# GpSimd's powers and layer-norm factor of groups 6 and 7 ahead of three remainders, and VectorE's group-7 steps ahead of its additions, in a two-layer graph network on eight cores

**Profile.** The page is one execution under the profiler, slowest core; times in us unless marked ns, Lnnn a source line. Parts: engine busy times, 40 slices in busy tenths (PEclk is TensorE's granted clock), DMA queues, the critical chain, the costliest instruction groups (busy, mean ns, idle before and its releaser), DMA issues.

```text
span 388.3 us, 7439 instructions; the slowest of 8 cores (383.3 to 388.3 us)
## 1 busy us (share of the span) xinstructions
PE 343.7 (88%) x2634; PEld 329.9 (85%) x2634; DVE 206.4 (53%) x387; ACT 106.9 (28%) x232; POOL 91.3 (24%) x98
## 2 busy tenths in 40 slices
PE   0066766999997999999999999999899999999996
PEld 0065666999987999999999999999799998988885
DVE  0346843694664458448454424122444687887734
ACT  0276554231530000000000000006003575787640
POOL 1021002102302200120303012000735566667220
PEclk9996577899997899999999999999999999999999
DMA  5999999999999899999999975533668061240001
GB/s 157 320 314 323 333 328 336 320 344 327 328 334 332 291 295 281 322 351 277 312 342 341 342 268 164 208 108 130 208 186 293 3 213 43 71 164 2 0 2 56
DMA packets 14869, 90.93 MB, mean 234 GB/s; under 512 B 1776, under 2 KB 2800, under 8 KB 4976
## 3 DMA queue, kind: packets, MB, share of 16 engines
q1 hardware_dynamic: 14832, 90.45, 70.7%
HBM read 89.92 MB, written 0.52 MB: 233 GB/s over the span
## 4 chain that ended last, share of the span: by engine, by line
PE 76%; DMA 14%; DVE 4%; ACT 3%; issue 2%; SPq 1%; DVEq 0%; ACTq 0%
PE ps L760 55%; DMA tiles<-adj 9%; PE ps L884 4%; PE ps L934 3%; PE ps L932 3%; PE ps L933 3%; DMA more_tiles<-adj 3%; DMA xs<-x 2%; PE ps L841 1%; PE ps L751 1%; ACT xs L671 1%; PE ps L801 1%; DVE rsum L502 1%; DVE xsum L490 1%; PE ps L871 1%
## 5 line engine op out<-in xcount | busy, mean ns | idle before, releaser
L760 PE MATMUL ps<-U,tiles 128*128 128x129 f32 (+1 forms) x1696 | 199.9, 279 | 5.0 <-DVE U L557 2.2
L760 PEld LDWEIGHTS ps<-U,tiles 128*128 128x128 f32 x1696 | 196.5, 195 | 6.1 <-issue 5.8
L704 ACT ACTIVATE hi<-tiles 128x1024 fp32r<-128x1024 f32 x16 | 16.6, 1051 | 157.1 <-PE ps L760 147.0
L573 DVE TENSOR_TENSOR acc<-acc,ps 128x258 f32<-128x258 f32 x56 | 23.2, 422 | 62.9 <-PE ps L760 62.7
L422 POOL TENSOR_TENSOR power<-degree,half_neg 128x4 f32<-128x4 f32 x8 | 8.1, 1009 | 153.5 <-DVE degree L523 153.5
L760 PE MATMUL ps<-U,more_tiles 128*128 128x129 f32 (+1 forms) x352 | 41.2, 275 | 0.1
L760 PEld LDWEIGHTS ps<-U,more_tiles 128*128 128x128 f32 x352 | 40.2, 191 | 0.5 <-issue 0.3
L751 PE MATMUL ps<-ident,hY 128*128 128x128 f32 x64 | 10.3, 314 | 27.7 <-ACT hY L666 23.9
L751 PEld LDWEIGHTS ps<-ident,hY 128*128 128x128 f32 x64 | 8.4, 162 | 28.7 <-issue 28.7
L801 PE MATMUL ps<-W1s,turned 128*128 128x128 f32 x128 | 25.3, 379 | 5.5 <-ACT turned L679 5.5
L801 PEld LDWEIGHTS ps<-W1s,turned 128*128 128x128 f32 x128 | 23.7, 286 | 7.2 <-issue 7.2
(11 more groups left out here) (77 smaller groups left out, 355.4 us busy)
## 6 DMA issues: line engine op xcount, KB each, us to landing
tiles<-adj SPq DMA_DIRECT2D x64, 1024.0 KB, 10.7
more_tiles<-adj SPq DMA_DIRECT2D x13, 1024.0 KB, 12.9
xs<-x SPq DMA_DIRECT2D x16, 512.0 KB, 7.8
out<-hY SPq DMA_DIRECT2D x4, 128.0 KB, 1.7
Wl1s<-Wl SPq DMA_DIRECT2D x1, 256.0 KB, 7.0
W1s<-W1t SPq DMA_DIRECT2D x1, 128.0 KB, 3.3
W2s<-W2t SPq DMA_DIRECT2D x1, 128.0 KB, 6.6
b2s<-b SPq DMA_DIRECT2D x1, 128.0 KB, 6.9
```

Source lines behind the costliest of these rows:

```text
L573: nc.vector.tensor_tensor(acc[:, at, 0:COL_ONE], acc[:, at, 0:COL_ONE], ps[:, 4 + half, 0:2 * UW].rearrange("p (b n) -> p b n", b=2)[:, :, ...
L704: nc.scalar.activation(hi[:, place], half_tile(stay[0], half)[0], ACT.Copy).then_inc(hi_ok, 1)
L760: last = nc.tensor.matmul(ps[:, bank, b * UW + cols.start:b * UW + cols.stop], tile[:, j, at:at + P], operand(j), start=opens and b == 0 a ...
```

**Old kernel.**

| | before |
|---|---|
| time, median of 3 runs | 388.96 us (388.27 to 389.14) |
| the profiled execution's own time | 389.87 us |
| its span on the slowest core (core 0) | 388.3 us |
| spans of the eight cores | 383.3 to 388.3 us |
| TensorE matmul busy | 343.7 us, 88% |
| VectorE busy | 206.4 us, 53% |
| ScalarE busy | 106.9 us, 28% |
| GpSimd busy | 91.3 us, 24% |
| chain that ended last, by engine | PE 76%, DMA 14%, DVE 4%, ACT 3%, issue 2% |

**Computes.**

```python
# x: [4096, 256], adj: [4096, 4096]; all float32
def layer0(h, adj):                       # A = adj + I
    h = (h @ W1.T + b1) @ W2.T + b2
    A = adj + eye(4096)
    r = power(A.sum(axis=1), -0.5)        # the degree's power, inf -> 0
    return (r[:, None] * A * r[None, :]) @ h

def layer1(h, adj):
    rowsum = adj.sum(axis=1)
    d = where(rowsum > 0, rowsum ** -0.5, 0)
    return relu((d[:, None] * adj * d[None, :]) @ h @ W + b)

h = maximum(layernorm(x), 0)
x = x + layer0(h, adj)
h = maximum(layernorm(x), 0)
return x + layer1(h, adj)
```

**Modification.** Three lists are reordered; every step remains, none is new. On GpSimd `pow1 6` moves ahead of `loop 5`, and `norm 7` and `pow0 7` ahead of the remainders `olo 2 1`, `olo 2 0` and `olo 0 1`. On ScalarE `sq 7`, which `norm 7` needs, moves ahead of four `ohi`. On VectorE `d1 6` moves from behind `eadd 7 2` to right behind `radd 6`; `degA 7` moves ahead of `add 5 5`, and `d0 7` and `scaleU 7` ahead of `add 4 4`. The rest of the diff is the same lists wrapped at other places, and blank lines.

```diff
 DVE_ORDER
-degA 6, add 1 5, d0 6, scaleU 6, radd 6, add 4 5, add 1 6, add 6 6, add 3 6, sum 7 7, add 0 6, add 5 6
-add 2 6, fold 7, eadd 7 2, d1 6, add 5 5, degA 7, add 4 4, d0 7, scaleU 7, add 2 5, badd, radd 7, lateadd 0
+add 1 5, d0 6, scaleU 6, radd 6, d1 6, add 4 5, add 1 6, add 6 6, add 3 6, sum 7 7, add 0 6, add 5 6, add 2 6
+fold 7, eadd 7 2, degA 7, add 5 5, d0 7, scaleU 7, add 4 4, add 2 5, badd, radd 7, lateadd 0, olov 0 0, add 4 6
...
 ACT_ORDER
-ecopy 5 0, ucopy 7, sq 6, ohi 0 0, ohi 0 1, ohi 2 0, sq 7, ohi 2 1, b2a 0, turned 0, b2a 2, turned 2, turned 3
+ucopy 7, sq 6, sq 7, ohi 0 0, ohi 0 1, ohi 2 0, ohi 2 1, b2a 0, turned 0, b2a 2, turned 2, turned 3, b2a 3
...
 POOL_ORDER
-loop 2, norm 5, pow0 3, loop 3, pow1 3, pow0 4, pow1 4, loop 4, pow0 5, norm 6, pow1 5, pow0 6, loop 5, loop 6
-olo 2 1, pow1 6, olo 2 0, norm 7, olo 0 1, pow0 7, ds 0, loop 7, pow1 7, b2 0, ds 2, b2 2, ds 3, norm2 0, b2 3
+loop 2, norm 5, pow0 3, loop 3, pow1 3, pow0 4, pow1 4, loop 4, pow0 5, norm 6, pow1 5, pow0 6, pow1 6, loop 5
+loop 6, norm 7, pow0 7, olo 2 1, olo 2 0, olo 0 1, ds 0, loop 7, pow1 7, b2 0, ds 2, b2 2, ds 3, norm2 0, b2 3
```

More of the change, by code:

```diff
@@ L51 @@
 turn 0, hidden 0, turn 1, hidden 1, turn 2, hidden 2, turn 3, hidden 3, turn 4, hidden 4, deg 0, turn 5
[L52 to L60, removed]
+hidden 5, col 0 0, erow 1 0, turn 6, erow 3 0, erow 7 0, erow 4 0, erow 6 0, hidden 6, deg 1, erow 2 0, col 0 1
+col 1 1, turn 7, erow 5 0, erow 2 1, hidden 7, erow 3 1, deg 2, erow 6 1, erow 5 1, erow 3 2, col 0 2, col 1 2
+col 2 2, erow 5 2, erow 7 1, erow 4 1, deg 3, erow 6 2, erow 4 2, col 0 3, col 3 3, col 2 3, row 4 3, col 1 3
+deg 4, row 5 3, col 1 4, col 3 4, col 0 4, row 5 4, col 2 4, deg 5, row 6 3, row 6 4, col 0 5, col 3 5, row 6 5
+col 1 5, deg 6, row 7 3, col 4 5, col 1 6, col 6 6, row 7 4, bprep, col 3 6, row 7 5, row 7 6, col 0 6, col 5 6
+col 2 6, erow 7 2, deg 7, col 5 5, col 4 4, col 2 5, late 0, col 4 6, turn0 0, late 2, proj 0, turn0 2, late 3
+proj 2, turn0 3, late 4, proj 3, turn0 4, late 6, proj 4, turn0 6, late 1, own 0, proj 6, turn0 1, late 5
+proj 1, late 7, turn0 5, own 2, proj 5, own 3, turn0 7, own 4, proj 7, own 6, own 1, own 5, own 7
 """
@@ L67 @@
 eadd 3 2, add 0 2, sum 3 4, add 1 2, sum 3 7, add 2 2, sum 3 5, eadd 5 2, sum 3 6, eadd 7 1, fold 3, eadd 4 1
-degA 3, eadd 6 2, d0 3, scaleU 3, eadd 4 2, d1 3, sum 4 6, add 0 3, add 3 3, sum 4 7, add 2 3, sum 4 5
-sum 4 4, fold 4, degA 4, add 1 3, d0 4, scaleU 4, sum 5 7, radd 4, add 1 4, add 3 4, sum 5 6, d1 4, add 0 4
-sum 5 5, fold 5, add 2 4, sum 6 7, degA 5, d0 5, scaleU 5, add 0 5, radd 5, sum 6 6, d1 5, fold 6, add 3 5
-degA 6, add 1 5, d0 6, scaleU 6, radd 6, add 4 5, add 1 6, add 6 6, add 3 6, sum 7 7, add 0 6, add 5 6
@@ L72 @@
-add 2 6, fold 7, eadd 7 2, d1 6, add 5 5, degA 7, add 4 4, d0 7, scaleU 7, add 2 5, badd, radd 7, lateadd 0
[L73 to L76, removed]
+degA 3, eadd 6 2, d0 3, scaleU 3, eadd 4 2, d1 3, sum 4 6, add 0 3, add 3 3, sum 4 7, add 2 3, sum 4 5, sum 4 4
@@ new lines @@
+fold 4, degA 4, add 1 3, d0 4, scaleU 4, sum 5 7, radd 4, add 1 4, add 3 4, sum 5 6, d1 4, add 0 4, sum 5 5
+fold 5, add 2 4, sum 6 7, degA 5, d0 5, scaleU 5, add 0 5, radd 5, sum 6 6, d1 5, fold 6, add 3 5, degA 6
+add 1 5, d0 6, scaleU 6, radd 6, d1 6, add 4 5, add 1 6, add 6 6, add 3 6, sum 7 7, add 0 6, add 5 6, add 2 6
+fold 7, eadd 7 2, degA 7, add 5 5, d0 7, scaleU 7, add 4 4, add 2 5, badd, radd 7, lateadd 0, olov 0 0, add 4 6
+lateadd 2, x1 0, d1 7, stats2 0, lateadd 3, x1 2, lateadd 4, stats2 2, x1 3, lateadd 6, stats2 3, ylow 0, x1 4
@@ L77 @@
+lateadd 1, stats2 4, ylow 2, x1 6, ylow 3, olov 3 0, lateadd 5, stats2 6, x1 1, lateadd 7, stats2 1, ylow 4
+x1 5, olov 4 0, stats2 5, olov 4 1, ylow 6, olov 6 1, olov 6 0, ylow 1, x1 7, stats2 7, olov 5 0, olov 1 1
+ylow 5, olov 5 1, ylow 7, olov 7 1
 """
 ACT_ORDER = """
-relu0 0, turned0 0, sq 0, relu0 1, ucopy 0, turned0 1, sq 1, ucopy 1, relu0 2, turned0 2, sq 2, relu0 3
-ucopy 2, turned0 3, relu0 4, ucopy 3, turned0 4, sq 3, ucopy 4, relu0 5, turned0 5, ucopy 5, relu0 6, sq 4
-ecopy 1 0, ecopy 3 0, turned0 6, ecopy 7 0, ecopy 4 0, ecopy 6 0, ecopy 2 0, relu0 7, sq 5, ucopy 6, turned0 7
@@ L82 @@
-ecopy 5 0, ucopy 7, sq 6, ohi 0 0, ohi 0 1, ohi 2 0, sq 7, ohi 2 1, b2a 0, turned 0, b2a 2, turned 2, turned 3
-b2a 3, relu 0, turned 4, b2a 4, yhi 0, relu 2, turned 6, yhi 2, b2a 6, ohi 3 0, relu 3, yhi 3, turned 1
-ohi 3 1, b2a 1, relu 4, b2a 5, turned 5, yhi 4, relu 6, ohi 4 0, yhi 6, ohi 4 1, b2a 7, ohi 6 0, relu 1
-ohi 6 1, yhi 1, ohi 1 0, turned 7, ohi 1 1, ohi 5 0, relu 5, ohi 5 1, yhi 5, ohi 7 0, relu 7, yhi 7, ohi 7 1
+relu0 0, turned0 0, sq 0, relu0 1, ucopy 0, turned0 1, sq 1, ucopy 1, relu0 2, turned0 2, sq 2, relu0 3, ucopy 2
@@ new lines @@
+turned0 3, relu0 4, ucopy 3, turned0 4, sq 3, ucopy 4, relu0 5, turned0 5, ucopy 5, relu0 6, sq 4, ecopy 1 0
+ecopy 3 0, turned0 6, ecopy 7 0, ecopy 4 0, ecopy 6 0, ecopy 2 0, relu0 7, sq 5, ucopy 6, turned0 7, ecopy 5 0
+ucopy 7, sq 6, sq 7, ohi 0 0, ohi 0 1, ohi 2 0, ohi 2 1, b2a 0, turned 0, b2a 2, turned 2, turned 3, b2a 3
+relu 0, turned 4, b2a 4, yhi 0, relu 2, turned 6, yhi 2, b2a 6, ohi 3 0, relu 3, yhi 3, turned 1, ohi 3 1, b2a 1
+relu 4, b2a 5, turned 5, yhi 4, relu 6, ohi 4 0, yhi 6, ohi 4 1, b2a 7, ohi 6 0, relu 1, ohi 6 1, yhi 1, ohi 1 0
@@ L86 @@
+turned 7, ohi 1 1, ohi 5 0, relu 5, ohi 5 1, yhi 5, ohi 7 0, relu 7, yhi 7, ohi 7 1
 """
@@ L88 @@
 norm 0, norm 1, pow0 0, loop 0, b1b, pow1 0, norm 2, pow0 1, pow1 1, loop 1, norm 3, norm 4, pow0 2, pow1 2
-loop 2, norm 5, pow0 3, loop 3, pow1 3, pow0 4, pow1 4, loop 4, pow0 5, norm 6, pow1 5, pow0 6, loop 5, loop 6
-olo 2 1, pow1 6, olo 2 0, norm 7, olo 0 1, pow0 7, ds 0, loop 7, pow1 7, b2 0, ds 2, b2 2, ds 3, norm2 0, b2 3
-ds 4, norm2 2, b2 4, ds 6, norm2 3, b2 6, ds 1, norm2 4, b2 1, ds 5, olo 3 1, norm2 6, b2 5, ds 7, norm2 1
-b2 7, norm2 5, olo 1 0, norm2 7, olo 7 0
+loop 2, norm 5, pow0 3, loop 3, pow1 3, pow0 4, pow1 4, loop 4, pow0 5, norm 6, pow1 5, pow0 6, pow1 6, loop 5
@@ L93 @@
+loop 6, norm 7, pow0 7, olo 2 1, olo 2 0, olo 0 1, ds 0, loop 7, pow1 7, b2 0, ds 2, b2 2, ds 3, norm2 0, b2 3
+ds 4, norm2 2, b2 4, ds 6, norm2 3, b2 6, ds 1, norm2 4, b2 1, ds 5, olo 3 1, norm2 6, b2 5, ds 7, norm2 1, b2 7
+norm2 5, olo 1 0, norm2 7, olo 7 0
 """
 LOAD_ORDER = """
-x 0, weights, t 0 7 17, x 1, t 0 4 16, t 0 3 15, x 2, t 0 6 14, t 0 1 13, x 3, t 0 5 12, t 0 0 11, t 0 2 10
-x 4, t 3 0 9, t 1 6 8, x 5, t 7 0 7, t 1 3 6, t 1 1 5, t 6 0 4, x 6, t 1 0 3, t 1 5 2, t 1 4 1, t 4 0 0
-t 1 2 17, t 1 7 11, x 7, t 2 2 3, t 2 0 9, t 2 6 7, t 2 3 0, t 5 0 11, t 2 7 4, t 2 1 9, t 2 4 13, t 3 1 5
@@ L99 @@
[L99 to L103, removed]
+x 0, weights, t 0 7 17, x 1, t 0 4 16, t 0 3 15, x 2, t 0 6 14, t 0 1 13, x 3, t 0 5 12, t 0 0 11, t 0 2 10, x 4
@@ new lines @@
+t 3 0 9, t 1 6 8, x 5, t 7 0 7, t 1 3 6, t 1 1 5, t 6 0 4, x 6, t 1 0 3, t 1 5 2, t 1 4 1, t 4 0 0, t 1 2 17
+t 1 7 11, x 7, t 2 2 3, t 2 0 9, t 2 6 7, t 2 3 0, t 5 0 11, t 2 7 4, t 2 1 9, t 2 4 13, t 3 1 5, t 2 5 4
+t 6 1 11, t 5 1 9, t 3 2 13, t 3 3 4, t 5 2 5, t 3 4 11, t 3 7 9, t 3 5 13, t 7 1 10, t 3 6 17, t 4 1 9, t 6 2 3
+t 4 2 5, t 4 4 10, t 4 6 9, t 4 7 3, t 4 3 5, t 4 5 15, t 5 3 4, t 5 4 3, t 5 7 0, t 5 5 5, t 2 4 6, t 5 6 4
+t 6 3 0, t 6 7 1, t 1 7 11, t 6 4 16, t 7 5 3, t 6 6 6, t 6 5 1, t 7 0 0, t 7 3 16, t 2 5 12, t 7 4 1, t 7 6 2
@@ L104 @@
+more, t 5 7 8, t 7 7 6, t 7 2 3, t 3 7 4, xa 0, t 2 7 7, t 0 7 5, t 4 7 10, xa 2, xa 3, t 6 7 12, t 7 5 5, xa 4
+t 7 3 9, xa 6, xa 1, xa 5, xa 7, t 7 1 7
 """
```

**Effect.** Slower: a run takes 0.66% more time than it did.

| | before | after |
|---|---|---|
| time, median | 389.1 us (6 runs) | 391.44 us (6 runs, 391.01 to 392.09) |
| ratio | | 1.0066, 95% interval 1.0051 to 1.0082 |
| the profiled execution's own time | 389.87 us | 391.59 us |
| span of its slowest core | 388.3 us (core 0) | 390.1 us (core 2) |
| degree product of group 7 to the first transpose of turn0 0, by core | 20.81 to 20.83 us on all eight | 23.57 to 23.60 us on six, 24.79 and 24.89 us on cores 0 and 1 |

The change made the kernel slower, by 2.3 us between the medians and 2.6 us (0.66% of 389.1) by the ratio. The prediction was 390.2 us with a range up to 390.8. The last two rows of the table say where the time went: all of it lies in one stretch of TensorE's work, which took 2.75 us more on most cores (23.58 - 20.83), and what follows took as long as before.

A forecast was written before the change was run, and what follows sets the result against it. TensorE was taken to bound the kernel, almost without a gap from 263 us on. A stall of 3.1 us replacing one of 1.82 gave +1.3 us, all arriving: 390.2 us, range 387.4 to 390.8.

The forecast's parts named there:

- The gain of 1.82 us by moving d1 6: TensorE's wait for add 5 5, stuck behind d1 6 held by GpSimd's remainder, was to vanish: 1.82 us.
- Two of the three short steps wait out a subtraction each: VectorE's d0 7 and scaleU 7 wait out GpSimd's second and third remainders; scaleU 7 ends near 284.6 instead of 280.3 us.
- The strongest way to the other side: scaleU's tensor_tensor operations don't wait for GpSimd; stall 0 to 0.8 us, kernel 387.1 to 387.9 us; faster by over 0.2%: 0.28.
- A stall of 3.1 us in place of 1.82, +1.3 us: On TensorE, col 2 5 waits for add 4 4 until about 285.1 instead of 282.0 us.
- The sum is +1.3 us: Whole-kernel total: new 3.1 us stall ahead of col 2 5 replaces the old 1.82 us one, giving 390.2 us.
- All of it arrives at the end: TensorE's chain runs on to the kernel's end, so all of the +1.3 us should show in the time.

**Why the prediction was wrong.**

The cause of the measured loss, outright: VectorE's addition that TensorE waits for was put behind short steps that GpSimd's subtractions hold up, so TensorE stood for 2.93 us instead of 1.82; and in the last microsecond of that wait or the first behind it its clock fell to 1.2 GHz, which cost another 1.65 us on most cores. The stretch spoken of here is that from the degree product of group 7 to the first transpose of turn0 0 on TensorE, which holds this wait. With GpSimd's three subtractions held back until the steps were done, and everything else as in the change, the stretch took 18.77 us instead of 23.58 (20.83 before the change) and the kernel was faster than before the change, at a ratio of 0.9928 (0.9904 to 0.9952). With the wait filled with useless matmuls the stretch took 21.95 us and the ratio was 1.0033, against 1.0073 for the change on the same chip.

- **The gain of 1.82 us by moving d1 6: right.** Its wait for GpSimd went from the path. Where nothing new came in its place, in the kernel with the subtractions held back, the stretch was 2.06 us shorter than before; so the place was worth 0.2 us more than the gap that the profile showed, as the records of matmuls that follow each other without a gap overlap by about that much (32 and 128 of them, with the gap between, take 3.82 + 14.54 = 18.36 us, and 160 in a row 18.12).
- **Two of the three short steps wait out a subtraction each: right.** Expected was an end of U near 284.6 us where the degree product ends at 274.76, 9.8 us later; measured were 280.48 and 270.77 us, 9.7 us. The steps took 2.29 and 2.12 us for 0.16 us of work. With two subtractions behind the power instead of three only one step was held, and the wait of TensorE was 0.98 us. The Trainium skill has this on the page "SBUF — State Buffer", section "Who interferes with whom": a VectorE instruction with two SBUF inputs contends with a GpSimd instruction that reads SBUF. The trace agrees for GpSimd's subtractions and additions: 2.29 us beside the one, 1.18 us beside the other. For GpSimd's power of four columns, which reads SBUF too, it doesn't, and the measurement decides: steps that began beside one took 0.17 and 0.16 us, as they do alone.
- **The strongest way to the other side, that tensor_tensor isn't held as scalar_tensor_tensor is: wrong, and given 0.28 with the rest of that side.** The scaling of four columns, a tensor_tensor, took 2.12 us beside the subtraction.
- **A stall of 3.1 us in place of 1.82, +1.3 us: nearly right.** It was 2.93, +1.11 us. The two cores whose clock didn't fall, 21.93 and 21.94 us for the stretch, and the kernel with the wait filled, 21.94 to 21.97 us, show this term by itself.
- **"The sum is +1.3 us": here the prediction failed.** The sum had one term where there are two. It took the products behind the stall at the pace that they had before, 3.58 us each. After a wait of 2.93 us the granted clock was 0.50 of 2.4 GHz, 1.2 GHz, for 3.4 us of work on one core and 5.9 us on another, and the 96 matmuls took 12.60 us and 13.81 us instead of 10.96. That is 1.65 us more on most cores, 2.9 us on two. 1.11 + 1.65 = 2.76 us is 0.71% of 389.1 us, inside the measured interval of 0.51 to 0.82%. What a longer stall does to the clock was not asked, only what it adds itself. The page of the kernel before should have raised the question: its slices of the granted clock begin with 9996577 where TensorE has gaps, and read 7 from 116 to 126 us. The timeline there, core 0 of the kernel before, shows a wait ahead of an earlier degree product, and 64 matmuls that take 10.18 us behind it where 64 like them took 7.33 before it:

```profile
104.69 7.33 PE L760 MATMUL ps<-U,tiles 128*128 128x130 f32 x64
...
121.16 1.54 PE L841 MATMUL ps<-pick_one,folded 128*128 128x2 f32 x8 [2.63 <-DVE folded L509]
122.56 10.18 PE L760 MATMUL ps<-U,tiles 128*128 128x130 f32 x64
```

The clock was 0.50 there from 122 to 128 us. It fell in or behind this wait, of 2.32 to 3.13 us, on all eight cores of the kernel before, and the 64 matmuls took 9.06 us on five of them and 10.04 to 10.18 us on three. So such a fall, and both its sizes, could be seen before the change was made. The page "TensorE: Matmul & The Clock Gate" of the Trainium skill, section "What's actually happening", names 1.2 GHz as the clock of an array that has been idle. The windows behind the waits agree with it in the level, 0.50 of 2.4 GHz; in the first 16 us of the profile, in which TensorE did nothing, the granted clock reads 1.00, and there the measurement decides.
- **All of it arrives at the end: right.** From the first transpose of turn0 0 to the end the cores took 93.6 to 93.8 us before and after.

The range was too narrow on the upper side for the same reason: it allowed for the stall being shorter, and not for a cost behind it.

**What to carry to other kernels.**

Before a short VectorE step with both operands in SBUF is put ahead of something that TensorE waits for, look at what GpSimd runs at that moment: each of its long additions or subtractions can hold one such step for its whole length, and a chain of dependent steps can be held again at the next link. Let GpSimd wait until the chain is through (here 3.99 us of its time for nothing, and the kernel faster than before the change by 0.7%), or put the addition ahead of the chain (faster by 0.55%); the stretch took 18.76 to 18.77 us both ways, so the runs don't tell which is better. And where a change makes TensorE wait longer, price not only the wait: ask what the clock will be behind it, by the pace of the same matmuls in stretches behind other waits.

**What the runs showed of the hardware that was not expected.**

- The clock fell behind a wait of 2.93 us on 14 of 16 cores in two profiled executions of the change, and not on the other two; it fell behind none of the waits of 1.82 us (8 cores) or 0.98 to 1.0 us (8 cores) at this place, nor with the wait filled (16 cores). What told the spared cores from the others the traces don't show. Nor is the length of a wait alone a rule to go by: ahead of the degree product at 116 to 120 us the clock stayed at 1.00 behind a wait of 2.42 us on core 0 of the change's profile, and fell behind one of 0.98 us on core 7 of the kernel with 26 matmuls filled in.
- What a fall costs differs: 1.65 us on most cores, 2.85 and 2.95 us on cores 0 and 1 of the profiled run (24.79 and 24.89 less 20.83 less 1.11), where it began earlier and the clock stayed low for longer.
- Useless matmuls in a wait gave time back: 1.0033 against 1.0073, with 13 products whose result nobody reads.
- GpSimd's power of four columns, though it too reads two operands in SBUF, doesn't hold VectorE: the three steps that began beside one (at 228.54, 228.88 and 229.21 us on core 0 of the change's profile, the power running to 229.41) took 0.17, 0.16 and 0.69 us.
